# Queries turned by VectorE in 32x32 blocks and stored through a regrouping pattern, in a two-layer channel-mixing kernel

**Trace summary.** One profiled execution on the slowest core, in us unless ns is written; L12 is line 12 of the kernel. 1 busy time (PEld: TensorE's weight loads), 2 busy tenths in 40 slices (PEclk: granted clock), 3 DMA queues, 4 the chain that ended last, 5 costly groups with the idle time before them and its releaser, 6 DMA issues.

```text
span 402.6 us, 6113 instructions; the slowest of 8 cores (399.3 to 402.6 us)
## 1 busy us (share of the span) xinstructions
PE 345.0 (86%) x2119; PEld 304.5 (76%) x2119; DVE 304.0 (75%) x546; ACT 244.1 (61%) x462; POOL 208.6 (52%) x187
## 2 busy tenths in 40 slices
PE   0000079999999999999999999999999999999997
PEld 0000069899999999999999997878887888888885
DVE  3687776887888888878887887578893777777775
ACT  1000425887788778877877765789985344444441
POOL 3000013765665566557656754899992344454451
PEclk9999997999999999999999999999999999999999
DMA  7999968143344334433444347878860254455445
GB/s 209 314 341 345 325 190 233 52 159 131 119 144 158 130 113 153 156 131 112 153 150 127 118 157 193 279 240 258 158 181 2 104 208 189 177 210 201 175 199 208
DMA packets 36942, 72.50 MB, mean 180 GB/s; under 512 B 2608, under 2 KB 19376, under 8 KB 36656
## 3 DMA queue, kind: packets, MB, share of 16 engines
q1 hardware_dynamic: 36912, 72.12, 54.5%
HBM read 47.47 MB, written 25.69 MB: 182 GB/s over the span
## 4 chain that ended last, share of the span: by engine, by line
PE 37%; DVE 29%; SPq 9%; ACT 8%; DVEq 6%; issue 5%; DMA 4%; POOL 2%; POOLq 0%
PE PS L960 22%; PE PS L863 10%; SPq L284 8%; DVE work L1064 5%; DVE work L1071 5%; DVEq L1078 5%; ACT work L559 5%; DVE ctxm L1041 4%; DMA x_sb<-x 4%; DVE qm L1049 4%; DVE qsum L1077 4%; DVE spare L1087 3%; ACT gram L579 1%; PE PS L702 1%; SPq L288 1%
## 5 line engine op out<-in xcount | busy, mean ns | idle before, releaser
L747 PE MATMUL PS<-wqk,xhl 128*128 128x256 f32 x744 | 97.4, 285 | 0.0
L747 PEld LDWEIGHTS PS<-wqk,xhl 128*128 128x128 f32 x744 | 91.2, 189 | 2.4
L960 PE MATMUL PS<-xhl,ws 128*128 128x512 f32 (+1 forms) x378 | 84.7, 386 | 0.0
L960 PEld LDWEIGHTS PS<-xhl,ws 128*128 128x128 f32 x378 | 70.2, 188 | 14.3
L413 POOL TENSOR_TENSOR work<-work,bn 128x512 f32<-128x512 f32 x32 | 33.6, 1048 | 67.8 <-DVE bn L1081 67.8
L495 POOL TENSOR_TENSOR xhl<-x_sb,xhl 128x512 fp32r<-128x512 f32 x32 | 41.7, 1303 | 50.9 <-ACT xhl L680 45.6
L680 ACT ACTIVATE xhl<-x_sb 128x512 fp32r<-128x512 f32 x62 | 39.1, 633 | 45.1 <-PE PS L960 45.1
L776 PE MATMUL PS<-xt,work 128*128 128x258 f32 x256 | 65.0, 383 | 0.3 <-ACT work L548 0.3
L1202 DVE SCALAR_TENSOR_TENSOR x_sb<-PS,sm,x_sb 128x512 f32<-128x512 f32 (+1 forms) x65 | 46.0, 742 | 20.7 <-PE PS L960 20.6
L527 ACT ACTIVATE xhl<-x_sb,sm 128x512 fp32r<-128x512 f32 x63 | 44.4, 709 | 9.4 <-DVE sm L1024 6.9
L776 PEld LDWEIGHTS PS<-xt,work 128*128 128x128 f32 x256 | 44.0, 191 | 5.1 <-ACT work L548 1.0
(11 more groups left out here) (220 smaller groups left out, 614.7 us busy)
## 6 DMA issues: line engine op xcount, KB each, us to landing
xt<-x_tok SPq DMA_DIRECT2D x32, 512.0 KB, 3.9
x<-x_sb SPq DMA_DIRECT2D x31, 512.0 KB, 2.7
x_sb<-x SPq DMA_DIRECT2D x12, 1024.0 KB, 21.0
q_dram<-work SPq DMA_DIRECT2D x30, 256.0 KB, 2.0
work<-q_dram SPq DMA_DIRECT2D x8, 512.0 KB, 5.2
xt<-q_dram SPq DMA_DIRECT2D x6, 512.0 KB, 4.9
x_sb<-x SPq DMA_DIRECT2D x5, 512.0 KB, 20.0
work<-se_w SPq DMA_DIRECT2D x4, 512.0 KB, 6.3
```

Of the source, the lines that this page charges most:

```text
L747: last = mm(ps_qk[g % 2][:, t, :], xhl[:, g % 2, b, h, t * P:(t + 1) * P], wqk[:, a, h, :], start=(n == 0), stop=(n == len(PARTS) * NH - 1))
L960: last = mm(final(n, o, cols), WS[:, a, h, o * P:(o + 1) * P], parts[:, b, h, cols], start=(h == halves[0] and m == 0), stop=(h == halves[ ...
```

**Starting point.**

| | before |
|---|---|
| time, median of 3 runs | 406.05 us (403.09 to 423.6) |
| the profiled execution's own time | 404.32 us |
| span of the profiled core (of the 8 cores) | 402.6 us (399.3 to 402.6) |
| TensorE matmul / weight load busy | 345.0 us (86%) / 304.5 us (76%) |
| VectorE busy | 304.0 us (75%) |
| ScalarE busy | 244.1 us (61%) |
| GpSimd busy | 208.6 us (52%) |
| DMA | 72.50 MB, 36942 packets |

**Task.**

```python
x = x + L0(_gn(x))
x = x + L1(_gn(x))

# L0
qkv = einsum('oc,bchw->bohw', qkv_w, x)            # 3 x 128 rows
q = softmax(q, over the 32 of a head) * scale
k = softmax(k, over the pixels)
v = v / N
context = einsum('bhdn,bhen->bhde', k, v)
out = einsum('bhde,bhen->bhdn', context, q)
y = einsum('oc,bchw->bohw', conv_w, out) + conv_b
y = (y - mean) * rsqrt(var + EPS) * gamma + beta   # mean, var over the pixels

# L1
pooled = mean(x, over the pixels)
hid = silu(pooled @ w_se1.T)
w_b = w_conv + (hid @ w_se_out.T).reshape(B, O, C)
out = einsum('bihw,boi->bohw', x, w_b)
```

**Change tried.** For 30 of the 32 chunks the queries are turned by one VectorE instruction that transposes every 32x32 block, and four stores per chunk (one per 32 partitions, in runs of 128 floats) put the blocks where the full transpose would have them. So that this gives whole runs, the pixels of a chunk are dealt to the four tiles in groups of 32 (chunk 0 keeps the plain order and stores with 16 smaller patterns), in the high and low parts of x and in the token-major copy of x that the host lays out. The last two chunks are still turned by TensorE. The sum of the queries over the pixels is no longer accumulated by ScalarE's copies but found from the gram matrix (each pixel's queries of a head sum to 1, so row sums of the gram matrix, over the 4 heads, are the sums of q). VectorE's low part of the first half of x goes to GpSimd, for which ScalarE writes a centred copy of x. ScalarE copies the row of maxima ahead of the exponential of the queries. The context sums alternate between two banks. In the mixing pass the last quads are added in pairs.

```diff
+        qT_by_tile = [qT[:, u, :].rearrange("p (j t b) -> p t j b", t=NT, b=SQ) for u in range(2)]
...
+        ps_qT_by_tile = ps_qT.rearrange("p (i t b) -> p t i b", t=NT, b=SQ)
+        ps_S = [PS[:, 4 + (NCH - 1 - g) % 2, 0:S1C] for g in range(NCH - 1)] + [PS[:, 0, 0:S1C]]
+        ps_gram, ps_qs = PS[:, 6, 0:2 * HID], PS[:, 1, 0:1]
...
+        def spilt(u, count):
+
+            return 16 * (P // SQ) * (count + (NT - 1 if u < PLAIN else 0))
+
+        def by_tile(g, n):
+
+            return n if g < PLAIN else n.rearrange("p (i t b) -> p t i b", t=NT, b=SQ)
+
+        def tiles(g, n):
+            return n if g < PLAIN else n.rearrange("p (t i b) -> p t i b", t=NT, b=SQ)
...
-        ADDS += [(4 * k, 4, h) for k in range(1, QUADS - 1) for h in range(NH)]
+        ADDS += [(4 * k, 4, h) for k in range(1, QUADS - 2) for h in range(NH)]
+        ADDS += [(NCH - 8 + 2 * n, 2, h) for h in range(NH) for n in range(2)]
...
-                sp.wait_ge(qT_sb, g + 1)
-                sp.dma_start(q_dram[g], qT[:, g % 2, :]).then_inc(q_st[g % 2], 16)
+                sp.wait_ge(qT_back, g + 1)
+                for i in range(P // SQ):
+                    src = qT[SQ * i:SQ * (i + 1), g % 2, :].rearrange("a (j n) -> a j n", n=P)
+                    if g < PLAIN:
+                        for t in range(NT):
+                            sp.dma_start(q_dram[g].rearrange("(j a) (t i b) -> i t a j b", a=DH, t=NT, b=SQ)[i, t],
+                                         src[:, :, SQ * t:SQ * (t + 1)]).then_inc(q_st[g % 2], 16)
+                    else:
+                        sp.dma_start(q_dram[g].rearrange("(j a) (i n) -> i a j n", a=DH, n=P)[i], src).then_inc(q_st[g % 2], 16)
...
-            def low(g):
-                pool.wait_ge(xm_ready, g - 1)
-                pool.wait_ge(xh_ready, NH * g)
-                gp.tensor_tensor(xhl[:, g % 2, 1, 1, :], x_mid[:, g % 2, :], xhl[:, g % 2, 0, 1, :].bitcast(F32),
-                                 ALU.subtract).then_inc(xl_ready, 1)
...
-            def low_3():
-                pool.wait_ge(x3_ready, 1)
-                pool.wait_ge(xh_ready, NH * 3 + 1)
-                gp.tensor_tensor(xhl[:, 1, 1, 0, :], x_3, xhl[:, 1, 0, 0, :].bitcast(F32),
+            def low(g, h):
+                pool.wait_ge(xm_ready, 1 if g == 2 else 2 * g - 3 - h)
+                pool.wait_ge(xh_ready, NH * g + 1 - h)
+                gp.tensor_tensor(xhl[:, g % 2, 1, h, :], x_mid[:, h, :], xhl[:, g % 2, 0, h, :].bitcast(F32),
                                  ALU.subtract).then_inc(xl_ready, 1)
...
-            low(2)
+            low(2, 1)
             for g in range(NCH - 1):
                 scale_q(g)
                 if g + 3 < NCH:
-                    low(g + 3)
+                    low(g + 3, 1)
                 low_q(g)
-                if g == 0:
-                    low_3()
+                if g + 3 < NCH:
+                    low(g + 3, 0)
             scale_q(NCH - 1)
...
-                sc.activation(xhl[:, g % 2, 0, h, :], x_sb[:, g, h, :], ACT.Identity, bias=NM[:, h:h + 1]).then_inc(xh_ready, 1)
+                sc.activation(tiles(g, xhl[:, g % 2, 0, h, :]), by_tile(g, x_sb[:, g, h, :]), ACT.Identity, bias=NM[:, h:h + 1]).then_inc(xh_ready, 1)
...
-            def centred(g):
-                if g >= 4:
-                    act.wait_ge(xl_ready, g - 3 if g < 6 else g - 2)
-                sc.activation(x_mid[:, g % 2, :], x_sb[:, g, 1, :], ACT.Identity, bias=NM[:, 1:2]).then_inc(xm_ready, 1)
+            def centred(g, h):
+                if g == 3 and h == 1:
+                    act.wait_ge(xl_ready, 1)
+                elif g >= 4:
+                    act.wait_ge(xl_ready, 2 * g - 5 - h)
+                sc.activation(tiles(g, x_mid[:, h, :]), by_tile(g, x_sb[:, g, h, :]), ACT.Identity, bias=NM[:, h:h + 1]).then_inc(xm_ready, 1)
...
             def copy_qT(g):
-                act.wait_ge(qT_ps, g + 1)
-                if g >= NCH - 2:
-                    dst = q_kept[:, g - (NCH - 2), :]
+                act.wait_ge(qT_ps, g - (NCH - 2) + 1)
+                if g == NCH - 1:
+                    ins = sc.activation(q_kept[:, 1, :], ps_qT, ACT.Copy, accum_out=qs_last)
                 else:
-                    dst = qT[:, g % 2, :]
-                    if g >= 2:
-                        act.wait_ge(q_st[g % 2], 16 * (g // 2))
-                sc.activation(dst, ps_qT, ACT.Copy, accum_out=qs[:, g:g + 1]).then_inc(qT_sb, 1)
+                    ins = sc.activation(q_kept[:, 0, :], ps_qT, ACT.Copy)
+                ins.then_inc(qT_sb, 1)
...
-                    centred(g + 2)
+                    centred(g + 2, 1)
                     high(g + 2, 1)
-                if g == 1:
-                    sc.activation(x_3, x_sb[:, 3, 0, :], ACT.Identity, bias=NM[:, 0:1]).then_inc(x3_ready, 1)
+                    if g >= 1:
+                        centred(g + 2, 0)
                 if g >= 1:
                     high_q(g - 1)
                 if g + 2 < NCH:
@@ -593,21 +612,17 @@
                 if g == 1:
                     act.wait_ge(vbias_ps, 1)
                     sc.activation(vbias[:, :], ps_vbias, ACT.Copy).then_inc(vbias_ready, 1)
+                copy_row(g)
                 if g == 0:
-                    copy_row(g)
                     exp_k(g)
                     exp_q(g)
                 else:
                     exp_q(g)
-                    copy_row(g)
                     exp_k(g)
                 rescale(g)
-                if g >= 2:
-                    copy_qT(g - 2)
...
-            copy_qT(NCH - 3)
...
             def transpose_back(g):
                 pe.wait_ge(qn_ready, g + 1)
-                if g >= 1:
-                    pe.wait_ge(qT_sb, g)
+                if g == NCH - 2:
+                    pe.wait_ge(acc_done, NCH - 2)
+                else:
+                    pe.wait_ge(qT_sb, 1)
                 for t in range(NT):
-                    last = transpose(ps_qT[:, t * P:(t + 1) * P], q_tok[:, g % 2, t, :], ident[:, :])
+                    last = transpose(ps_qT_by_tile[:, t, :, :], q_tok[:, g % 2, t, :], ident[:, :])
                 last.then_inc(qT_ps, 1)
...
-                    if 1 <= g < NCH - 1:
-                        pe.wait_ge(acc_done, g)
+                    if 2 <= g < NCH - 1:
+                        pe.wait_ge(acc_done, g - 1)
...
                 gram_matrix(g - 2)
-                transpose_back(g - 2)
-                product_S(g - 1, range(1))
+                product_S(g - 1, range(NT // 2))
                 transpose_max(g)
-                product_S(g - 1, range(1, NT))
+                product_S(g - 1, range(NT // 2, NT))
                 row_of_max(g)
...
+            pe.wait_ge(lowg_ready, 1)
+            mm(ps_qs, gram_q[:, :], ones[:, 0:1], start=True, stop=True).then_inc(qs_ps, 1)
...
+            def transpose_q(g):
+                dve.wait_ge(qn_ready, g + 1)
+                if g >= 2:
+                    dve.wait_ge(q_st[g % 2], spilt(g % 2, g // 2))
+                v_.transpose(qT_by_tile[g % 2], q_tok[:, g % 2, :, :].rearrange("p t (j a) -> p t j a", a=DH)).then_inc(qT_back, 1)
...
-                if g + 2 < NCH and g != 1:
-                    low(g + 2)
+                if g >= 1:
+                    transpose_q(g - 1)
+                if g == 0:
+                    low(2)
                 sums_q(g)
                 if g >= 2:
                     accumulate(g - 1)
...
+            v_.tensor_reduce(qs_rows, ps_gram, axis=AXX, op=ALU.add)
...
+            v_.scalar_tensor_tensor(qs_most, ps_qs, 0.5, qs_rows, ALU.mult, ALU.add)
+            dve.drain()
+            dve.wait_ge(qT_sb, 2)
+            v_.scalar_tensor_tensor(mu[:, 0:1], qs_most, 1.0 / HEADS, qs_last, ALU.mult, ALU.add).then_inc(mu_ready, 1)
...
+        tokens = np.array(x[b].reshape(C, NCH, P // SQ, NT, SQ).transpose(1, 2, 4, 3, 0)).reshape(NCH, P, NT, C)
+        tokens[:PLAIN] = x[b].reshape(C, NCH, NT, P)[:, :PLAIN].transpose(1, 3, 2, 0)
```

More of the change, by code:

```diff
@@ L24 @@
 SCRATCH = 1024
+SQ = 32
+PLAIN = 1
 def block_program(nc, x, x_tok, qkv_t, conv_t, vecs_in, w1_t, se1_t, se_w, out):
@@ L101, in block_program @@
         MThl = ws[:, :, :, :].rearrange("p s h c -> p (s h c)")[:, 0:2 * C].rearrange("p (s c) -> p s c", s=2)
-        x_mid = work[:, 6 * T:8 * T].rearrange("p (u n) -> p u n", u=2)
+        x_mid = work[:, 6 * T:8 * T].rearrange("p (h n) -> p h n", h=2)
         xhl = sb("xhl", [P, 2, 2, NH, T], F32R)
@@ L105, in block_program @@
         q_kept = sb("q_kept", [P, 2, T])
-        x_3 = q_kept[:, 1, :]
         qhl_tok = qhl[:, :, :].rearrange("p u (t s c) -> p u t s c", t=NT, s=2)
@@ L145, in block_program @@
         bn_rest = bn[:, :, :, :].rearrange("p h c s -> p (h c s)")[:, C:]
-        qs = bn_rest[:, 0:NCH]
+        qs_last, qs_rows, qs_most = (bn_rest[:, n:n + 1] for n in range(3))
         qinv = bn_rest[:, NCH:NCH + 2 * NT * HEADS].rearrange("p (u a) -> p u a", u=2)
@@ L150, in block_program @@
         hid = convT[:, 0:4]
```

(79 more changed lines are left out.)

**After the run.** Run time went down by 1.6%.

The changed kernel took 398.18 us (median, 397.0 to 411.62, 4 runs) against 404.94 us for the kernel before on the same chip. In some executions of every kernel here the cores of one die show a lower granted clock than those of the other and the time is some per cent longer; medians are over all executions, ratios over the undisturbed ones. The ratio is 0.9839, 95% interval 0.9801 to 0.9876: 1.2 to 2.0% faster, about 6.5 us, where 12 us had been forecast.

A forecast was written before the change was run, and what follows sets the result against it. The prediction took VectorE's chain and a TensorE that looks full to bound the 32-chunk pass. A period about 0.4 us shorter over 30 chunks gave 12 us, the ends about cancelling: 394 us, range 386 to 405.

The forecast's parts named there:

- The period in the steady part: Middle stage, 30 chunks: VectorE's period falls by about 0.4 us to 5.3 us, 12 us less in all.
- What binds: Middle stage before the change: TensorE looks full, and VectorE's chain sets the pace too; one chunk takes 5.71 us.
- TensorE's share: TensorE, 30 chunks: four transposes with their loads leave, 0.56 us of load time; its period falls to about 5.2 us.
- The block transposition: VectorE, middle stage: takes over the block transposition, estimated at 0.7 us, and gives up a subtraction of 0.74 us.
- the prediction's counter-case: VectorE, middle stage: transposition takes 1.3 us rather than 0.7; period 5.7 to 5.9 us, time 405 to 412 us.
- The row of maxima: ScalarE, middle stage: copying the row first should halve VectorE's wait of 0.87 us a chunk.
- GpSimd: Middle stage: a fourth GpSimd pass of 1.28 us a chunk fits with under 0.5 us to spare.
- The other counter-case: Middle stage: GpSimd's four passes and VectorE slow each other; period 5.7 to 5.9 us, time 405 to 412 us.
- The stores: Middle stage: four stores of 512-byte runs land in the two chunks they have, DMA engines at 0.43.
- The ends: Mixing pass: finer pieces at its end gain another microsecond; new small steps before it take about as much back.
- The likeliest case of 394 us: Whole kernel: 394 us expected, with a range of 386 to 405 us.
- the high chance of more than 2%: Whole kernel: faster by over 2% was given 0.66, within 2% 0.24, slower by over 2% 0.10.

**Why the prediction was half right.**

The kernel became faster because the pass over the 32 chunks had two limits of almost the same length, and the change shortened both: the period of a chunk fell from 5.74 to 5.32 us. It became faster by only half of the forecast, 6.5 us instead of 12, because the store of chunk 0's queries, which is split into sixteen DMAs, was issued over 10.3 us on the profiled core and held VectorE, and behind it the other engines, once for 5.6 us: 7.5 us with the lower clock behind it. With that store cut to four DMAs the kernel took 393.5 us, ratio 0.9671.

- **The period in the steady part.** The prediction said 5.3 us, 0.4 us less than before, for 30 chunks. Measured 5.32 us, 0.42 us less. The number was right, and partly by luck: it was forecast as the length of VectorE's chain, with TensorE at 5.2 us. In the changed kernel TensorE sets it alone. VectorE's wait fell by 0.69 us and its pass by 0.04 us, so its own chain would allow about 5.0 us (an estimate from 5.74 us and these two).
- **What binds.** The prediction named two limits of the kernel before: VectorE's chain, and a TensorE that looks full. Both held. With VectorE's wait for the row cut in the kernel before and TensorE left alone, the period was 5.83 us and the one undisturbed run took 406.28 us, as the kernel before (405.46 to 407.31 us). With TensorE relieved and the row copied late, the period was 5.62 us, 0.12 us less than before, and the time 407.11 us, ratio 1.0013, as the stall at the first store took back the 0.12 us a chunk. Only both together gave 0.42 us a chunk, and the changed kernel's chain is TensorE alone, 5.31 us.
- **TensorE's share.** What the four transposes cost TensorE was sized by their weight loads, 0.56 us a chunk. In the chain of the kernel before with only the row copied early they take 0.44 us. The term was 0.12 us too large, and with a correct one TensorE's period comes to 5.3 rather than 5.2 us.
- **The block transposition.** VectorE's transposition of 128x512 was estimated at 0.7 us from other passes over 128x512; it took 0.702 us. The Trainium skill, "Vector Engine (DVE) Microarchitecture Reference", section "The reshape front-end and per-opcode configuration", has the 32x32 transposition sustain one element per cycle per lane. By that an estimate is that it costs about as much as other passes over 512 elements, and the trace agrees: 702 ns beside 692 ns for the pass that shifts the keys by their row of maxima. So the prediction's counter-case, a transposition of 1.3 us, did not come.
- **The row of maxima.** Copying it ahead of the exponential of the queries was to halve the 0.87 us wait; it fell to 0.18 us. With the row copied late again and all else of the change kept, the wait was 0.86 us, so the order of the copy is what removes it. The 0.69 us that it fell are about the 0.63 us of the exponential that stood ahead of the copy. Whether the context products, now split two and two around the transposes of the maxima, add to that was not tried.
- **GpSimd.** A fourth pass of 1.28 us a chunk was to fit with under 0.5 us to spare. It took 1.30 us, and 0.46 us of idle time a chunk were left. The other counter-case, GpSimd and VectorE slowing each other, did not come either: GpSimd's query pass went from 1298 to 1299 ns.
- **The stores: the step that failed.** The prediction said that "the four stores of 512-byte runs should land in the two chunks that they have". On the profiled core that is true of every chunk but the first; on four other cores one later transposition waited 0.6 to 0.8 us. Chunk 0, kept in plain pixel order, is stored by sixteen patterns of 128-byte runs, which are in the diff but not in the sum. They were issued from 79.6 to 89.9 us, the transposition of chunk 2 waited 5.6 us for their end, and TensorE's granted clock was 0.60 from 93.6 to 100 us. With chunk 0 stored like the others (and its queries so left in another order in DRAM) the wait was gone and the kernel took 393.5 us, ratio 0.9671, 13.4 us under the kernel before on that chip: about what was forecast for the whole change. With sixteen stores of 512-byte runs and 8 partitions each it took 396.86 us, ratio 0.9758, and the mean wait of the cores was 2.5 us instead of 4.6 us. So about half of the cost stays with the sixteen issues, and about half goes with their form. On every core of both kernels the wait was the time of the sixteen issues less 4.5 to 4.7 us.
- **The ends.** A microsecond gained by adding the last pixels of the mixing pass in finer pieces, and as much lost by new small steps ahead of that pass, was expected. By the profiled cores, the stretch from the last query scaling to the steady mixing grew from 6.9 to 7.6 us (250.36 to 257.30 before, 244.20 to 251.84 after), with a VectorE step for the sum of the queries that stands in the chain for 1.32 us, and the rest of the kernel shrank by 1.0 us (402.6 - 257.3 = 145.3 and 396.1 - 251.8 = 144.3 us). Whether the pieces did that was not isolated.

The range of 386 to 405 us held the time. The likeliest case of 394 us and the high chance of more than 2% did not come, for the first store above all: with that store cut to four DMAs the kernel was 3.3% faster, where 394 us meant 3.0%.

**What to carry to other kernels.**

Where two engines' chains have nearly the same period, shortening one alone can show almost nothing: look for the wait that would take over, and change both before judging either. Price the exceptions of a loop as well as its body: a first iteration with other access patterns, multiplied DMAs and a buffer that is due two iterations later can take back half of what the body gains. Count DMA issues and not only bytes, since each held its queue for 0.30 to 0.43 us here even at 16 KB. And an idle stretch of TensorE can be paid again in its clock afterwards, as here behind 2.8 and 5.0 us without matmuls.

**What the runs showed of the hardware.**

- One DMA issue of 16 KB held the queue for 0.43 us in the median on all eight cores when it stored 32 partitions in 128-byte runs. With 8 partitions and 512-byte runs it was 0.43 us on cores 1, 3, 5 and 7 and 0.30 us on cores 0, 2, 4 and 6 of the same execution. Four of 64 KB mostly took 2.1 us together. The former single store of 256 KB took 0.33 us.
- Now and then an issue takes much longer. Among the sixteen with 128-byte runs the longest took 1.0 to 2.9 us, depending on the core, with 512-byte runs 0.6 to 1.1 us. It is not peculiar to short runs: of the 64 KB stores with 512-byte runs in the changed kernel's loop the longest took 1.4 to 2.2 us.
- After 5.0 us without matmuls TensorE's granted clock was 0.60 from 93.6 to 100 us; on the profiled core of the kernel with sixteen wide stores it was 0.73 over the same window, after 2.8 us. On that kernel's core 0 the idle stretch was 0.95 us and the clock stayed at 1.00.
- The Trainium skill, "VectorE: DVE Perf Modes", section "The three transpose paths", states that VectorE transposes independent 32x32 blocks and never a whole 128x128. No trace shows the blocks themselves, but the regrouping that they need is left to the stores, and the packets rose from 36942 to 51630 for the same 72.50 MB. On the profiled core no wait on a store shows in the steady part for it; the DMA share rose from 0.43 to 0.56 from 120 to 160 us.
